# Attention: the last but one tile of each unit in one slot instead of two, and another order of masks and contexts on TensorE

### Which function is being tuned?

```python
causal = k_pos <= q_pos
masked = jnp.where(causal, scores, NEG)
chunk_max = masked.reshape(b, N_HEADS, s, n_chunks, 16).max(axis=-1)
_, topk_idx = jax.lax.top_k(chunk_max, 8)
tok_mask = jnp.repeat(chunk_mask(topk_idx), 16, axis=-1)
allowed = causal & (tok_mask | (k_pos < 128) | (k_pos > q_pos - 128))
attn = softmax(where(allowed, scores, NEG)); out = attn @ v
...
x = layernorm(x + out @ wo.T)
h = x @ A; keep 16 of 64 gates; x = layernorm(x + (h * gates) @ B * 2)
```

### What was edited?

The last but one tile has one slot. Its mask is open for all chunks after the query's own, and for the query's own chunk whole; where that chunk was not chosen, the keys up to the query's place are closed again by one more product: a pattern `same` (same chunk, not after the query) times a diagonal `Dg`, which holds 1 for each query whose own chunk of that tile was not chosen. VectorE makes the value `cd` of that chunk by an addition and a minimum, GpSimd makes `Dg` in four operations of 128 columns and opens the chunks by an addition in place of a memset. Units of two tiles take their mask from a constant. On TensorE the next unit's mask is turned before the last slot instead of after it, ScalarE copies it before that slot's exponential, and a unit's first two contexts come after its third slot.

```diff
+    same = din("same", [128, 128], BF16)
+    near = din("near", [128, 4, 16])
+    offc = din("offc", [128, 4, 8])
+    offd = din("offd", [128, 128])
+    first = din("first", [128, 16])
...
-            sl += [(t - 2, t - 2, "low"), (t - 2, t - 1, "high"), (t - 1, t - 1, "low")]
+            sl += [(t - 2, t - 2, "same"), (t - 1, t - 1, "low")]
...
+    nsel = [int(v) for v in np.cumsum([t > 2 for t in tiles])]
     slot_end = [int(v) for v in np.cumsum([len(s) for s in slots])]
 
+    same_slot = {nsel[s]: slot_end[s] - 1 for s in range(NS) if tiles[s] > 2}
...
+    def contexts_after(s, k):
+
+
+        out, n = [], len(slots[s])
+        if k == 0 and s:
+            m = len(slots[s - 1])
+            out += [(s - 1, j) for j in ((0, 1) if m == 2 else (m - 1,))]
+        if k == 2:
+            out += [(s, 0), (s, 1)]
+        elif k > 2:
+            out.append((s, k - 1))
+        return out
...
+        Cd = [sb2(f"Cd{j}", [128, 4, 8], F32) for j in range(2)]
+        cd = [sb2(f"cd{j}", [128, 4], F32) for j in range(2)]
+        Dg = [sb2(f"Dg{j}", [128, 4, 128], BF16) for j in range(2)]
...
-            if tri:
-                te.matmul(pst[r % 2][:], identb[:], con["tri_" + tri][:], start=False, stop=False)
+            if tri == "low":
+                te.matmul(pst[r % 2][:], identb[:], con["tri_low"][:], start=False, stop=False)
+            elif tri == "same":
+                te.wait_ge(dgd, nsel[s])
+                te.matmul(pst[r % 2][:], con["same"][:], Dg[nsel[s] % 2][:].rearrange("p h q -> p (h q)"),
+                          start=False, stop=False)
             if k == 0:
                 te.wait_ge(mtev, s + 1)
             te.matmul(pst[r % 2][:], con["expand"][:, et * 128:(et + 1) * 128], mT[s % 2][:],
...
-            if k == 0 and s:
-                te.wait_ge(ond, 2 * s)
             te.wait_ge(ex, r + 1)
             for h in range(4):
+                if k == 0 and s and h % 2 == 0:
+                    te.wait_ge(ond, 2 * s - 1 + h // 2)
...
-            lag = None
             for s in range(NS):
                 ahead = 0
                 for k in range(len(slots[s])):
+                    if s + 1 < NS and k == len(slots[s]) - 1:
+                        pe_maskT(s + 1)
                     pe_slot(s, k)
                     for j in range(ahead, pieces_before(s, k)):
                         pe_piece(s + 2, j)
                     ahead = pieces_before(s, k)
-                    if lag:
-                        pe_context(*lag)
-                    lag = (s, k)
+                    for what in contexts_after(s, k):
+                        pe_context(*what)
                     if s and k == min(2, len(slots[s]) - 1):
                         pe_turn(s - 1)
                 if s + 2 < NS:
                     for j in range(ahead, len(pieces[s + 2])):
                         pe_piece(s + 2, j)
-                if s + 1 < NS:
-                    pe_maskT(s + 1)
-            pe_context(*lag)
+            for j in range(2):
+                pe_context(NS - 1, j)
             pe_turn(NS - 1)
...
+            if t > 2:
+                d = nsel[s]
+                if d >= 3:
+                    vec.wait_ge(dgd, d - 2)
+                vec.tensor_tensor(Cd[d % 2][:], Cm[p][:, :, n - 16:n - 8], con["offc"][:], ALU.add).then_inc(cand, 1)
+                vec.wait_ge(cand, d)
+                vec.tensor_reduce(cd[d % 2][:], Cd[d % 2][:], AX.X, ALU.min).then_inc(cdd, 1)
...
-            vec.wait_ge(zr, 2 * s + 2)
             if s >= 2:
                 vec.wait_ge(ot, s - 1)
             for b in range(2):
+                vec.wait_ge(zr, 2 * s + b + 1)
...
+            p, n, d = s % 3, tiles[s] * 8, nsel[s]
             gp.wait_ge(t8d, s + 1)
             gp.tensor_scalar(ngm[:], t8[p][:, :, 0:1], -1.0, None, ALU.mult).then_inc(mneg, 1)
-            gp.tensor_tensor(Cm[p][:, :, 0:16], Cm[p][:, :, 0:16], con["force"][:], ALU.add).then_inc(forced, 1)
-            gp.wait_ge(forced, s + 1)
-            gp.memset(Cm[p][:, :, n - 8:n], 1e30).then_inc(own, 1)
-            gp.wait_ge(own, s + 1)
-            for h in range(4):
-                ins = gp.tensor_scalar(sel[:, h, 0:n], Cm[p][:, h, 0:n], t8[p][:, h, 7:8], 2e30, ALU.is_ge, ALU.mult)
-            ins.then_inc(seld, 1)
-            gp.wait_ge(seld, s + 1)
+            if n > 16:
+                gp.tensor_tensor(Cm[p][:, :, 0:16], Cm[p][:, :, 0:16], con["force"][:], ALU.add).then_inc(forced, 1)
+                gp.wait_ge(cdd, d)
+                gp.tensor_tensor(Cm[p][:, :, n - 16:n], Cm[p][:, :, n - 16:n], con["near"][:], ALU.add).then_inc(near, 1)
+                gp.wait_ge(forced, d)
+                gp.wait_ge(near, d)
+                for h in range(4):
+                    ins = gp.tensor_scalar(sel[:, h, 0:n], Cm[p][:, h, 0:n], t8[p][:, h, 7:8], 2e30,
+                                           ALU.is_ge, ALU.mult)
+                ins.then_inc(seld, 1)
+                gp.wait_ge(seld, d)
             gp.wait_ge(mneg, s + 1)
             if s >= 2:
                 gp.wait_ge(mt, s - 1)
             for h in range(4):
-                ins = gp.tensor_scalar(M[s % 2][:, h, 0:n], sel[:, h, 0:n], -1e30, ngm[:, h, 0:1], ALU.add, ALU.min)
+                if n > 16:
+                    ins = gp.tensor_scalar(M[s % 2][:, h, 0:n], sel[:, h, 0:n], -1e30, ngm[:, h, 0:1],
+                                           ALU.add, ALU.min)
+                else:
+                    ins = gp.tensor_scalar(M[s % 2][:, h, 0:n], con["first"][:], ngm[:, h, 0:1], None, ALU.min)
             ins.then_inc(md, 1)
+            if n > 16:
+                if d >= 3:
+                    gp.wait_ge(st, same_slot[d - 2])
+                for h in range(4):
+                    ins = gp.tensor_scalar(Dg[d % 2][:, h, :], con["offd"][:], cd[d % 2][:, h:h + 1],
+                                           t8[p][:, h, 7:8], ALU.add, ALU.is_lt)
+                ins.then_inc(dgd, 1)
             gp.wait_ge(md, s + 1)
...
                     if r >= 6:
                         sc.wait_ge(av, r - 5)
+                    if s + 1 < NS and k == len(slots[s]) - 1:
+                        act_maskT(s + 1)
                     sc.wait_ge(st, r + 1)
                     sc.activation(PT[r % 6][:], pst[r % 2][:], AF.Exp, scale=scale).then_inc(ex, 1)
                     if s and k == min(3, len(slots[s]) - 1):
                         act_turn(s - 1)
-                if s + 1 < NS:
-                    act_maskT(s + 1)
             act_turn(NS - 1)
...
-    tri_high = np.tile(np.triu(np.full((128, 128), NEG, np.float32)), (1, 4)).astype(ml_dtypes.bfloat16)
+    k_, q_ = np.arange(128)[None, :], np.arange(128)[:, None]
+    same = np.where((k_ // 16 == q_ // 16) & (k_ <= q_), np.float32(NEG), np.float32(0)).astype(ml_dtypes.bfloat16)
+    c8 = np.broadcast_to((np.arange(8)[None, :] - np.arange(128)[:, None] // 16)[:, None, :], (128, 4, 8))
+    near = np.concatenate([np.where(c8 >= 0, -4 * NEG, 0), np.full((128, 4, 8), -4 * NEG)], 2).astype(np.float32)
+    offc = np.where(c8 == 0, 0, -4 * NEG).astype(np.float32)
+    offd = np.where(k_ == q_, 0, -4 * NEG).astype(np.float32)
...
+        first = np.full((128, 16), -4 * NEG, np.float32)
         if par == 0:
+            first[:, 0:8] = NEG
```

More of the change, by code:

```diff
@@ L43, in build @@
     tri_low = din("tri_low", [128, 512], BF16)
-    tri_high = din("tri_high", [128, 512], BF16)
+    same = din("same", [128, 128], BF16)
[3 more added lines that the diff above has]
+    first = din("first", [128, 16])
     pad = din("pad", [128, 4, 8])
@@ L79, in build @@
             con = {n: ab(n + "_sb", sh, dt) for n, sh, dt in (
[L80 to L85, removed]
+                ("tri_qk", [128, 128], BF16), ("tri_low", [128, 512], BF16), ("same", [128, 128], BF16),
+                ("expand", [128, 2048], BF16), ("pad", [128, 4, 8], F32), ("force", [128, 4, 16], F32),
+                ("near", [128, 4, 16], F32), ("offc", [128, 4, 8], F32), ("offd", [128, 128], F32),
+                ("first", [128, 16], F32))}
+            for dst, src in ((identb, ident), (con["tri_qk"], tri_qk), (con["pad"], pad),
+                             (con["force"], force), (con["near"], near), (con["offc"], offc), (con["first"], first),
+                             (con["offd"], offd), (con["same"], same), (con["tri_low"], tri_low),
+                             (con["expand"], e16g)):
                 sync.dma_start(out=dst[:], in_=src).then_inc(consts, 16)
-            te.wait_ge(consts, 7 * 16)
-            vec.wait_ge(consts, 7 * 16)
-            gp.wait_ge(consts, 7 * 16)
+            te.wait_ge(consts, 11 * 16)
+            vec.wait_ge(consts, 11 * 16)
+            gp.wait_ge(consts, 11 * 16)
             Kb = slot0.rearrange("p (b c) k -> p b (c k)", b=2)
@@ L357, in stage_attn @@
     sync, gp, vec, sc, te = nc.sync, nc.gpsimd, nc.vector, nc.scalar, nc.tensor
-    (clear, s1, cm, cb, t8d, mneg, forced, own, seld, md, mt, mtev, st, ex, av, zr, ond, ot, otev) = [
```

(25 more changed lines are left out.)

### What did one profiled run look like?

How to read it: one execution, slowest core, us unless ns; L and a number is a source line. 1 busy time by engine, 2 the same in 40 slices (tenths; PEclk the granted TensorE clock), 3 DMA queues, 4 the chain that set the end, 5 groups by cost and what they waited for, 6 DMA issues and landing times.

```text
span 2554.6 us, 38964 instructions; the slowest of 8 cores (2538.4 to 2554.6 us)
## 1 busy us (share of the span) xinstructions
PE 2304.9 (90%) x13248; PEld 1112.2 (44%) x13248; DVE 882.3 (35%) x1931; ACT 718.0 (28%) x1118; POOL 465.0 (18%) x983
## 2 busy tenths in 40 slices
PE   4689999999999995888888888888899999989997
PEld 2244444444444442444444444444444444445443
DVE  0212112122121214754754754763012211133276
ACT  0102112112111112555555455455100000014354
POOL 4010101101011102424433433433000000000000
PEclk9799999999999997999999999999999999989998
DMA  9947345435344422303111210100256776568465
GB/s 159 163 77 121 52 89 101 81 72 78 71 77 83 66 50 81 59 26 65 28 41 37 57 43 12 32 8 5 50 132 152 176 157 163 136 177 203 145 242 206
DMA packets 93420, 241.02 MB, mean 94 GB/s; under 512 B 10544, under 2 KB 27184, under 8 KB 82736
## 3 DMA queue, kind: packets, MB, share of 16 engines
q0 software_dynamic: 43408, 117.98, 29.1%
q1 hardware_dynamic: 40608, 103.78, 12.1%
q10 hardware_dynamic: 9216, 16.78, 2.2%
HBM read 306.10 MB, written 50.36 MB: 140 GB/s over the span
## 4 chain that ended last, share of the span: by engine, by line
PE 83%; DMA 5%; ACT 4%; issue 3%; DVE 3%; POOL 1%; another core or an unknown queue 0%; SPq 0%; ACTq 0%; DVEq 0%; POOLq 0%
PE pf L217 30%; PE pw L716 15%; PE pso L493 6%; PE ps L453 5%; PE pst L480 5%; PE pB L964 4%; PE pst L474 4%; PE pf L201 4%; DMA zscr<-zst 2%; PE pA L804 2%; PE pA L805 2%; ACT PT L622 2%; DMA XA<-xbT 2%; PE pst L477 1%; ACT mT L606 1%
## 5 line engine op out<-in xcount | busy, mean ns | idle before, releaser
L217 PE MATMUL pf<-XA,WS 128*128 128x512 bf16 x3584 | 776.3, 379 | 6.5 <-DMA WS<-wP 6.5
L217 PEld LDWEIGHTS pf<-XA,WS 128*128 128x128 bf16 x3584 | 350.7, 98 | 428.6 <-issue 8.7
L622 ACT ACTIVATE PT<-pst 128x512 bf16<-128x512 f32 x632 | 377.5, 597 | 352.1 <-PE pst L480 345.8
L716 PE MATMUL pw<-WS,XA 128*128 128x512 bf16 x2048 | 446.8, 381 | 7.0 <-DVE zst L728 6.1
L540 DVE TENSOR_REDUCE Cm<-ps 128x32 f32<-128x512 f32 (+1 forms) x640 | 357.6, 628 | 24.1 <-PE ps L455 16.8
L271 DVE TENSOR_TENSOR t<-pf,ck 128x512 f32<-128x512 f32 x96 | 66.4, 692 | 750.3 <-PE pf L217 581.2
L716 PEld LDWEIGHTS pw<-WS,XA 128*128 128x128 bf16 x2048 | 201.0, 98 | 252.6 <-issue 14.7
L493 PE MATMUL pso<-Vb,PT 128*128 128x129 bf16 x2528 | 246.4, 220 | 60.5 <-DVE On L562 46.2
L480 PE MATMUL pst<-mT,expand_sb 128*128 128x512 bf16 x632 | 239.8, 379 | 40.7 <-ACT mT L606 40.7
L493 PEld LDWEIGHTS pso<-Vb,PT 128*128 128x128 bf16 x2528 | 169.2, 97 | 212.5 <-issue 174.7
L474 PE MATMUL pst<-Qr,WS 128*128 128x512 bf16 x632 | 240.6, 381 | 0.0
(11 more groups left out here) (89 smaller groups left out, 1681.0 us busy)
## 6 DMA issues: line engine op xcount, KB each, us to landing
WS<-wP POOLq DMA_DIRECT2D x192, 256.0 KB, 8.1
WS<-woP POOLq DMA_DIRECT2D x32, 1024.0 KB, 9.3
XA<-xbT POOLq DMA_DIRECT2D x32, 512.0 KB, 86.7
wres<-xo ACTq DMA_DIRECT2D x64, 256.0 KB, 8.3
zscr<-zst SPq DMA_DIRECT2D x64, 256.0 KB, 8.1
zp<-zscr SPq DMA_DIRECT2D x32, 512.0 KB, 6.2
XA<-zscr SPq DMA_DIRECT2D x6, 2048.0 KB, 10.6
y<-XA SPq DMA_DIRECT2D x12, 1024.0 KB, 5.7
```

The costliest lines, as they stand in the source:

```text
L217: ins = te.matmul(ps[bank][:], WS[:, m % 4, c, :], x, start=(c == 0), stop=(c == 31))
L622: sc.activation(PT[r % 6][:], pst[r % 2][:], AF.Exp, scale=scale).then_inc(ex, 1)
L716: ins = te.matmul(pw[i][:], OB[:, h * OWN + i * 128: h * OWN + (i + 1) * 128], ring[:, p % 3, c, :], start=(h == 0), stop=(h == 31))
```

### How fast was the old version?

| | before |
|---|---|
| time, median of 3 | 2555.11 us |
| the profiled execution's own time | 2556.36 us |
| span of the profiled core | 2554.6 us |
| TensorE matmul busy | 2304.9 us (90%) |
| VectorE busy | 882.3 us (35%) |
| ScalarE busy | 718.0 us (28%) |
| GpSimd busy | 465.0 us (18%) |

### What was expected?

The prediction took TensorE's order of work to pace the attention stage. 50 us from slots plus 65 us from waits, less a 15 us charge, made 100 us gained: 2455 us, between 2430 and 2490.

### What happened to the run time?

Run time went down by 3.4%.

The changed kernel takes 2468.23 us against 2555.11 us; the ratio is 0.9659, with a 95% interval of 0.9638 to 0.9681, so it is faster by 3.4%. Executions in which the cores of one die were granted a lower clock (0.815, with 2818 to 2826 us on those four cores, in one of them) are left out on both sides.

The account below looks back on a forecast made before the run.

Parts of the forecast that it names:

- 50 us for the slots: Attention stage on TensorE: one slot fewer in each of 56 units, 0.9 us each, 50 us in all.
- 65 us for two waits of TensorE at the ends of the units: Before a unit's first context: some 65 of 87 us waiting for copied mask and division come back.
- The charge for the short units: Growing groups' short units: held up by VectorE's maxima and GpSimd's later masks, 15 us lost.
- The new work beside the path: Engines beside TensorE: two small VectorE operations per unit; GpSimd 3 us per unit, 170 us in all.
- The strongest way to the other side: VectorE and GpSimd pace short units, early masks block TensorE and ScalarE; waits return, slots' 50 us lost: about 2560 us.

### Why was the prediction right?

The forecast was 2455 us with a range of 2430 to 2490 us; the kernel takes 2468.23 us. The cause that it named is the one that the runs show: TensorE paces the attention stage, and it now has less to do there and waits less where one unit of 128 queries ends and the next begins. The stage went from 804.2 to 719.2 us, in three parts:

1. One slot less in 56 of the 64 units (a slot makes one key tile's masked scores for a unit). With the slot alone taken out, and all else in the order of before, the stage takes 758.0 us: 46.2 us less, or 0.83 us per slot. The prediction took 0.9 us, 50 us in all, from 0.99 us between two slots' starts.
2. The mask turned one slot earlier. Where it is early in all units but those of two tiles, the stage takes 704.3 us, and where it is late in all, 744.8 us: 40.5 us, about as much as TensorE had waited for the copy of the mask (40.7 us before). Asked for early in the units of two tiles as well, as the change does it, it takes 719.2 us, so 14.9 us of this are lost again.
3. A unit's first contexts held back to its third slot, with the waits for the division split in two: with their old order put back the stage takes 732.3 us, so they are worth 13.1 us.

46.2 + 40.5 - 14.9 + 13.1 = 84.9 us, and 85.0 us were measured.

**Where the sum was too high.** It had 50 us for the slots, 65 us for two waits of TensorE at the ends of the units (40.7 us for the copied mask, 46.2 us for VectorE's division), and a charge of 15 us for the short units: 100 us. The mis-sized term is the 65 us, which measured 53.6 us (40.5 and 13.1); the slot gave 4 us less than its term, and the charge was the size of the loss. Of the two waits, the first was won about whole and the second only to a small part. Slots of other work did come to stand over the division, and TensorE's wait for it (46.2 us) vanished. But the wait moved: before its first contexts TensorE now makes scores, these need banks that VectorE empties, and VectorE is busy at that moment with another unit's eight largest and the division. TensorE waits 45.7 us for banks. With the contexts' old order this wait is 2.2 us and that for the division 53.5 us. The two lists see much the same span of VectorE's work from two places.

**The charge for the short units was right in size, in part by luck.** The prediction put it down to VectorE's maxima and to GpSimd's later masks. The loss of 14.9 us lies in the units of two tiles that open the four growing groups: against the kernel with the mask late in units of two tiles, they are 3.9, 4.6, 3.9 and 4.6 us longer, and the rest of the stage is some 2 us shorter. The mask that TensorE waits for there is not made more slowly: from the eight largest to the mask GpSimd needs 4.9 us, as in the kernel before and as in the kernel in which the loss is absent. It is asked for before there is anything to cover it. In the third group TensorE then stands for 5.31 us, makes no scores, and VectorE stands as long. With the mask moved back behind the last slot in units of two tiles alone, that unit's step falls from 11.69 to 7.07 us and the kernel takes 2454.58 us.

**The new work beside the path cost nothing in the changed kernel.** GpSimd's diagonals took 3.13 us per unit (3 us were estimated) and its busy time in the stage rose from 319.91 to 486.43 us. With three of the four diagonals left out, 130 us of GpSimd's time, the kernel takes 2467.22 us, the same. The diagonal follows the mask on GpSimd and is used only in the unit's last but one slot.

**The strongest way to the other side** had all the waits at the ends of the units come back under new names and the slots' 50 us lost too. The first half happened in large part to one of the two waits, the one for the division; the slots' part was not lost: with the slot alone the units of 8, 12 and 16 tiles became 0.8 to 1.2 us shorter, so TensorE paced them.

### What carries over to other kernels?

A wait that is covered by moving work over it is won only if that work does not need the same engine: put over VectorE's division, score pieces that VectorE must empty turned 46.2 us of waiting into 45.7 us of another, and 13.1 us were gained. The mask's copy on ScalarE, covered by products that need nothing of it, gave 40.5 us where 40.7 us had been waited. An operand asked for earlier should be checked at the shortest unit, where the chain that makes it is longest against the work in hand. The list of waits alone shows neither: 73.4 us of new ones stood in it against 86.9 us of old ones, while the order was worth 38.8 us of the stage (758.0 to 719.2). Why the list and the stage differ so much was not looked into.

### What did the runs show of the hardware that was not expected?

Behind the 5.31 us in which TensorE stood idle its clock had fallen. The changed kernel in the stretches of the wait, behind it, and after that (the clock stands after the five engines' busy times):

```profile
1181.90:1187.80 5.90, 0.59 (x10) 0.44 (x9) 2.74 (x13) 0.41 (x1) 4.02 (x12) 0.72 0.99 182
1187.80:1191.80 4.00, 4.00 (x20) 2.15 (x21) 1.45 (x3) 1.77 (x3) 3.09 (x4) 0.56 0.77 289
1191.80:1195.20 3.40, 3.23 (x22) 1.60 (x21) 3.05 (x14) 1.20 (x2) 0.78 (x3) 1.00 0.11 28
```

Behind the wait, 4.00 us ran at a mean granted clock of 0.56: products of 512 columns started 0.43 us apart (1188.18 and 1188.61), at the level of 1.2 GHz, and 0.22 us apart from 1191.82 on, at 2.4 GHz. The Trainium skill, "TensorE: Matmul & The Clock Gate", Part 1, states that the array's clock has these two levels and is set by how busy TensorE has been, with 426.7 and 215.7 ns from one product of 512 columns to the next; this trace agrees. By an estimate from these rows, the same products would have taken 0.56 of the 4.00 us at the full clock, 1.8 us less. The other three growing groups show the same: behind waits of 4.40, 5.40 and 5.39 us TensorE ran at about half clock for 3 to 6 us.

These stretches can't be put down to the early mask as a price on top of the wait. A growing group lost 3.9 to 4.6 us at its opening, less than the wait alone, and the kernel with the mask late in units of two tiles has such stretches as well: there TensorE waited 2.13 us for the mask of the unit of six tiles, and from 1194.4 to 1199.6 its products of 512 columns started 0.43 us apart. An estimate from slices of 1 us (TensorE's busy time in a slice times the share of the clock that was missing) gives 10.6 us for the whole stage of the changed kernel, 5.4 us for that kernel and 2.4 us for the one before. So by this estimate some 5 us of the 14.9 us at most are the clock's; no run measures that share by itself.
